# Norm factors refined on GpSimd, four PSUM banks for the slots, and a low half in three parts

### What does this kernel compute?

```python
x = x + jnp.tanh(g_xattn[0]) * _L0_xattn_ref(ctx_1024, _layernorm(x, axis=-1))
x = x + jnp.tanh(g_ffn[0]) * _L0_ffn_ref(_layernorm(x, axis=-1), ...)
...
def _L0_xattn_ref(enc_outputs, dec_outputs):
    a_t = jnp.einsum('bed,btd->bet', enc_outputs, dec_outputs)
    a_t = jax.nn.softmax(a_t, axis=-1)          # over the tokens t
    return jnp.einsum('bet,bed->btd', a_t, enc_outputs)
...
    logits = xt @ gate_w + gate_b
    idx = jnp.argmax(logits, axis=-1)           # one of 8 experts for each token
    all_out = jnp.einsum('td,edh->teh', xt, expert_w) + expert_b[None]
    sel = jnp.einsum('te,teh->th', jax.nn.one_hot(idx, 8), all_out)
    out = sel @ out_w + out_b
```

### What was edited?

Three parts. (1) VectorE computes only the reciprocal of the root for the second and third set; the Newton step and the offset are done on GpSimd, in two preparing and five dependent instructions, and GpSimd splits context tiles 2 and 3 after the norms and not between them. VectorE runs the low halves of groups 4 and 5 ahead of the first chunk's maximum, TensorE takes the second chunk of the tokens in halves and no longer waits for the sixth low half before the fourth chunk's high products. (2) The outputs of the slots rotate over four PSUM banks in place of two. (3) The low half of the last 65 rows of p is made in three parts, columns 0-255, 256-511 and 512-2047; the last one stands behind the first residual, and TensorE waits for it ahead of token tile 4, ScalarE ahead of the first expert weights.

```diff
-        O_BANKS = (5, 1)
+        O_BANKS = (5, 1, 2, 3)
...
+            def scale(g):
+
+                w = slice(*SETS[g])
+                m = 4 * g
+                pool.wait_ge(stat2_done, SETS[g][1])
+                nc.gpsimd.tensor_scalar(spread[:, w], stat2[:, w, 1], EPS, None, ALU.add).then_inc(spread_done, 1)
+                nc.gpsimd.tensor_scalar(centre[:, w], stat2[:, w, 0], -1.0, None, ALU.mult).then_inc(spread_done, 1)
+                pool.wait_ge(spread_done, 2 * g)
+                pool.wait_ge(rs_done, m + 1)
+                nc.gpsimd.tensor_tensor(newt[:, w], spread[:, w], rs[:, w], ALU.mult).then_inc(newt_done, 1)
+                pool.wait_ge(newt_done, 3 * g - 2)
+                nc.gpsimd.tensor_tensor(newt[:, w], newt[:, w], rs[:, w], ALU.mult).then_inc(newt_done, 1)
+                pool.wait_ge(newt_done, 3 * g - 1)
+                nc.gpsimd.tensor_scalar(newt[:, w], newt[:, w], -0.5, 1.5, ALU.mult, ALU.add).then_inc(newt_done, 1)
+                pool.wait_ge(newt_done, 3 * g)
+                nc.gpsimd.tensor_tensor(rs[:, w], newt[:, w], rs[:, w], ALU.mult).then_inc(rs_done, 3)
+                pool.wait_ge(rs_done, m + 4)
+                nc.gpsimd.tensor_tensor(nmr[:, w], centre[:, w], rs[:, w], ALU.mult).then_inc(nmr_done, 1)
...
             split_columns(1, P)
+            scale(1)
             norm_tiles(1)
-            pool.wait_ge(ctxT_loaded[1], 16)
-            split_columns(2, P)
-            split_columns(3, P)
+            scale(2)
             norm_tiles(2)
             norm_tiles(3)
-            for j in range(4, 8):
+            pool.wait_ge(ctxT_loaded[1], 16)
+            for j in range(2, 8):
                 split_columns(j, P)
...
             act.wait_ge(ctxn_ready, NS)
-            act.wait_ge(p_lo_ready, NS + 1)
-            act.wait_ge(p_lo_pool_ready, NF)
...
             y2T_out(0, 0)
+            act.wait_ge(p_lo_ready, NS + 2)
+            act.wait_ge(p_lo_pool_ready, NF)
             weight_high(0, 0, 0, 1)
...
             statistic(2 * XG)
-            scale(1)
+            inverse_root(1)
...
             group_low(0)
-            scale(2)
+            inverse_root(2)
             group_low(1)
...
+            group_low(4)
+            group_low(5)
             chunk_max(0)
-            for n in range(4, NG):
-                group_low(n)
+            group_low(6)
+            group_low(7)
             chunk_max(1)
...
-            prob_low(NF, REST, 0, slice(2 * P, T))
+            prob_low(NF, REST, 0, slice(2 * P, 4 * P))
...
-                bank = ps[:, O_BANKS[n % 2], :]
+                bank = ps[:, O_BANKS[n % 4], :]
...
             residual(0, 0)
+            prob_low(NF, REST, 0, slice(4 * P, T))
             residual_scale(0, 0)
...
-            first_high(0, 1)
+            first_half(1, 0)
+            first_half(1, 1)
             first_high(1, 1)
...
             first_low(0, 1)
-            pe.wait_ge(tr_lo_done, 6)
+            first_low(0, 2)
             first_high(0, 3)
-            first_low(0, 2)
             first_low(0, 3)
...
             attend(3, 1, range(11, NS))
+            pe.wait_ge(p_lo_ready, NS + 2)
             attend(4, 0, range(6))
...
-                if n >= 2:
-                    pe.wait_ge(o_done, n - 1)
+                if n >= 4:
+                    pe.wait_ge(o_done, n - 3)
```

More of the change, by code:

```diff
@@ L186, in bass_flamingo_gated_block @@
         newt = sb("newt", [P, NT], F32)
+        spread = sb("spread", [P, NT], F32)
+        centre = sb("centre", [P, NT], F32)
         nmr = sb("nmr", [P, NT], F32)
@@ L255, in bass_flamingo_gated_block @@
             "c_ready x1_done b6_done b2_done bsd_ready brs_done bnmr_ready")
+        spread_done, newt_done = sems("spread_done newt_done")
         y2_ready, y2T_ready, y2T_hi_done, y2T_lo_done = sems("y2_ready y2T_ready y2T_hi_done y2T_lo_done")
@@ L665, in group_low, with inverse_root @@
                 nc.vector.tensor_tensor(lo, src, hi, ALU.subtract).then_inc(tr_lo_done, 1)
+            def inverse_root(g):
+                dve.wait_ge(sd_ready, g + 1)
+                nc.vector.reciprocal(rs[:, slice(*SETS[g])], sd[:, slice(*SETS[g])]).then_inc(rs_done, 1)
             def scale(g):
@@ L670, in scale @@
                 m = 4 * g
-                dve.wait_ge(sd_ready, g + 1)
-                nc.vector.reciprocal(rs[:, w], sd[:, w]).then_inc(rs_done, 1)
+                inverse_root(g)
                 dve.wait_ge(rs_done, m + 1)
@@ L1075, in first_high, with first_half @@
                                          start=k == 0 and part is cT_hi, stop=False)
-            def first_half(h):
-                pe.wait_ge(tr_hi_done, h + 1)
+            def first_half(c, h):
+                pe.wait_ge(tr_hi_done, 2 * c + h + 1)
                 pe.wait_ge(cT_ready, 1)
@@ L1083, in first_half @@
                     for part in (cT_hi, cT_lo):
-                        nc.tensor.matmul(ps[:, 0, w], part[:, 0, k * P:(k + 1) * P], yT_hi[:, k, w],
+                        nc.tensor.matmul(ps[:, c, w], part[:, 0, k * P:(k + 1) * P], yT_hi[:, k, c * BANK + 2 * P * h:c * BANK + 2 * P * (h + 1)],
                                          start=h == 0 and k == 0 and part is cT_hi, stop=False)
@@ L1108, in _ @@
             transposes(1)
-            first_half(0)
-            first_half(1)
+            first_half(0, 0)
+            first_half(0, 1)
             first_high(1, 0)
@@ L1294, in slot_bias @@
             def slot_bias(n):
-                if n >= 2:
-                    pe.wait_ge(o_done, n - 1)
+                if n >= 4:
+                    pe.wait_ge(o_done, n - 3)
                 w = 2 * O if turns[n] < NP else O
-                nc.tensor.matmul(ps[:, O_BANKS[n % 2], 0:w], ones16[:, :], bias2[:, slot_columns(n)], start=True, stop=False)
+                nc.tensor.matmul(ps[:, O_BANKS[n % 4], 0:w], ones16[:, :], bias2[:, slot_columns(n)], start=True, stop=False)
             def slot_products(n):
@@ L1310, in slot_products @@
                             pe.wait_ge(fold_lo_done, NU)
-                        ins = nc.tensor.matmul(ps[:, O_BANKS[n % 2], 0:w], y2T[:, n % 4, part, k, :], other[:, k, columns],
+                        ins = nc.tensor.matmul(ps[:, O_BANKS[n % 4], 0:w], y2T[:, n % 4, part, k, :], other[:, k, columns],
                                                start=False, stop=m == 3 * KD - 1)
```

### What did one profiled run look like?

One profiled execution on the slowest core, in us unless ns is written; L12 is line 12 of the kernel. 1 busy time (PEld: TensorE's weight loads), 2 busy tenths in 40 slices (PEclk: granted clock), 3 DMA queues, 4 the chain that ended last, 5 costly groups with the idle time before them and its releaser, 6 DMA issues.

```text
span 214.0 us, 4966 instructions
## 1 busy us (share of the span) xinstructions
PE 197.3 (92%) x1518; PEld 140.9 (66%) x1518; DVE 165.1 (77%) x526; ACT 118.0 (55%) x186; POOL 141.5 (66%) x176
## 2 busy tenths in 40 slices
PE   0987999999999999989999999999999999999870
PEld 0844444444444445868889898999999889766640
DVE  1898599999999999776977776757667884877750
ACT  2369488888888888746235243333445335645310
POOL 2569969679877344904969788888788710277663
PEclk9999999999999999999999999999999999999996
DMA  5989999999100600010124132140413114477321
GB/s 158 371 264 348 303 252 266 281 267 260 60 0 0 196 0 0 3 62 0 28 75 126 47 128 83 69 123 26 122 50 121 56 53 124 109 218 198 110 77 39
DMA packets 24700, 27.11 MB, mean 127 GB/s; under 512 B 2644, under 2 KB 23080, under 8 KB 24682
## 3 DMA queue, kind: packets, MB, share of 16 engines
q1 hardware_dynamic: 22730, 22.40, 38.2%
q0 software_dynamic: 1680, 4.22, 5.4%
q10 hardware_dynamic: 272, 0.26, 0.4%
HBM read 12.65 MB, written 13.76 MB: 123 GB/s over the span
## 4 chain that ended last, share of the span: by engine, by line
PE 65%; DVE 22%; ACT 4%; issue 3%; DMA 2%; POOLq 1%; POOL 0%; SPq 0%; DVEq 0%; ACTq 0%
PE ps L1172 20%; PE ps L1059 19%; PE ps L1148 10%; PE ps L1311 6%; DVE p_lo L755 4%; DVE smax L735 4%; DVE stat L654 2%; DMA xr<-in_x_dram 2%; PE ps L1285 2%; PE ps L1074 2%; PE ps L1091 2%; PE ps L1182 2%; PE ps L1298 2%; DVE yT_lo L665 1%; ACT prob L537 1%
## 5 line engine op out<-in xcount | busy, mean ns | idle before, releaser
L1172 PE MATMUL ps<-cT_hi,p_hi 128*128 128x256 f16 x208 | 56.0, 272 | 0.8 <-DVE xr L845 0.8
L1172 PE MATMUL ps<-cT_hi,p_lo 128*128 128x256 f16 x194 | 52.8, 272 | 0.0
L1172 PE MATMUL ps<-cT_lo,p_hi 128*128 128x256 f16 x194 | 52.8, 272 | 0.0
L394 POOL TENSOR_TENSOR p_lo<-prob,p_hi 128x1024 f16<-128x1024 f32 (+1 forms) x12 | 25.5, 2127 | 17.2 <-ACT p_hi L542 17.2
L469 POOL TENSOR_SCALAR stage<-stage 128x512 f32<-128x512 f32 x16 | 23.9, 1493 | 17.6 <-ACT prob L570 10.0
L537 ACT ACTIVATE prob<-ps,nbias 128x2048 f32<-128x2048 f32 (+1 forms) x13 | 25.6, 1968 | 12.4 <-DVE nbias L738 8.7
L490 POOL DMA_INDIRECT out_dram<-p_lo x19 | 18.9, 993 | 20.0 <-DVE p_lo L978 17.1
L735 DVE TENSOR_REDUCE smax<-ps 128x1 f32<-128x2048 f32 (+1 forms) x12 | 27.5, 2289 | 2.4 <-PE ps L1091 2.1
L755 DVE TENSOR_TENSOR p_lo<-prob,p_hi 128x1024 f16<-128x1024 f32 (+2 forms) x14 | 28.4, 2029 | 1.1 <-ACT p_hi L542 1.1
L542 ACT ACTIVATE p_hi<-prob 128x2048 f16<-128x2048 f32 (+1 forms) x13 | 24.8, 1910 | 0.4
L1059 PE MATMUL ps<-yT_hi,cT_hi 128*128 128x512 f16 (+1 forms) x88 | 22.6, 379 | 0.1
(11 more groups left out here) (183 smaller groups left out, 456.7 us busy)
## 6 DMA issues: line engine op xcount, KB each, us to landing
sorted_rows<-empty SPq DMA_DIRECT2D x4, 2201.5 KB, 23.5
stage<-in_L_ffn_expert_w_t_dram SPq DMA_DIRECT2D x8, 512.0 KB, 4.1
p_lo<-sorted_rows SPq DMA_DIRECT2D x19, 129.5 KB, 2.3
xr<-in_x_dram SPq DMA_DIRECT2D x3, 512.0 KB, 6.4
ctx<-in_ctx_dram SPq DMA_DIRECT2D x1, 1536.0 KB
stage<-in_ctx_t_dram SPq DMA_DIRECT2D x1, 768.0 KB, 8.6
stage<-in_ctx_t_dram SPq DMA_DIRECT2D x1, 577.0 KB, 9.5
xr<-in_x_dram SPq DMA_DIRECT2D x2, 256.0 KB, 4.1
```

What stands on the lines that cost most here:

```text
L394: nc.gpsimd.tensor_tensor(p_lo[:, bass.ds(j, 1), POOL_T:T].rearrange("p a t -> p (a t)"), prob[:, b, POOL_T:T], p_hi[:, bass.ds(j, 1), POO ...
L1172: ins = nc.tensor.matmul(ps[:, C_BANKS[b], 0:D], left[0:right.shape[0], j, bass.ds(i * P, P)], right, start=j == 0 and m == 0, stop=j == N ...
```

### How fast was the old version?

| what | value |
|---|---|
| time, median of 3 runs (lowest to highest) | 216.74 us (216.37 to 216.76) |
| the profiled execution | 216.08 us, its span 214.0 us |
| busy share of TensorE, VectorE, ScalarE, GpSimd | 92%, 77%, 55%, 66% |
| TensorE busy in 5-17, 17-27, 27-68 us | 10.29, 9.34, 41.00 us |
| TensorE busy in 68-95, 95-120, 120-182 us | 26.21, 24.69, 61.85 us |
| TensorE busy in 182-192, 192-207 us | 9.84, 13.20 us |
| VectorE busy in 192-207 us | 11.49 us |
| TensorE's wait before the first products on the third set of tokens | 0.51 us, at 19.97 us |
| third set: root on ScalarE, offsets on VectorE | start 14.37 us, 15.65 us |
| last part of p_lo (65 rows x 1792) | 1.94 us, from 92.30 us |
| double slot, each of its two sums | 0.48 us |
| norm of a slot on VectorE | 0.46 us |
| first scores of the loop | 26.67 us |

### What did the forecast say?

The prediction took TensorE to bound the kernel nearly everywhere, so only its idle time or later start counts. Start +1.0, middle -0.5 and slots -1.6 gave -1.1 us: 215.6 us, from 214.1 to 217.2.

### Did it help?

The edit hardly moved the run time (+0.29%).

The changed kernel takes 217.24 us (median of 8 runs, 216.98 to 217.90), against 216.68 us (216.19 to 217.03) before on the same chip: ratio 1.0029, 95% interval 1.0015 to 1.0043. It is slower by 0.3 to 0.9 us, where 1.1 us less was forecast. The profiled execution was the slowest of its eight, with 217.90 us and a span of 216.1 us. 0.77 us of its distance to the profile before is no part of the change: a load of tokens arrived later, and the first set's offsets (the last step of its norm, on VectorE), which the change doesn't touch, start at 8.91 us in place of 8.14 us.

The account below looks back on a forecast made before the run.

Parts of the forecast that it names:

- The start: Up to the loop of the scores: the third set's transposes start about 1.5 us later, 0.5 us comes back; sum +1.0 us.
- the delay of the second set: Start: five dependent GpSimd steps of at least 0.3 us replace 0.8 us on VectorE; second set about 1.0 us later.
- a relieved VectorE: Start: VectorE, with less work, gives back the 0.5 us for which TensorE waited behind it at 19.97 us.
- sets the rest: Start: TensorE runs almost without a gap after 17.09 us up to the scores' loop, so the third set's transposes decide.
- The middle: First residual and second norm: only a quarter of p's 1.94 us part stays ahead of the residual; sum -0.5 us.
- The new wait for the second norm's transposes: Middle: the rest of p's part stands before the second norm's first scale; its transposes may wait up to 0.3 us.
- The slots: Slots: four banks remove TensorE's 1.8 us of waits; three periods give 0.9 us, the end 0.7; sum -1.6 us.
- VectorE was named as the limit: Slots: with the waits gone, VectorE's work for three slots, about 4.0 us with gaps, limits against a period of 4.3.

### Why was the prediction wrong?

**The main cause.** The kernel is slower because its first part costs more than the four banks give: alone, the first part (refining on GpSimd with the new orders) took 218.67 us, 2.1 us over the kernel before, and the banks alone 215.40 us, 1.0 us under it. Within that part it is GpSimd. With only the refining given back to VectorE, the changed kernel took 216.09 us, under the kernel before (ratio 0.9976 against 1.0029); with GpSimd's splits of two context tiles ahead of the third set's norms as well, 215.05 us (0.9932). So by the ratios the refining on GpSimd costs 1.1 us, and the late splits, once it is gone, 1.0 us. What is left of the change is a gain of 1.5 us, 1.0 us of it by the banks.

**The start, said to cost 1.0 us.** The refining on GpSimd was forecast to delay the transposes of the third set of tokens by 1.5 us; they start 1.86 us later, reckoned from the first set's offsets (a step ahead of the change). One GpSimd step took 0.3 us from start to start, as taken, and the third set added 0.5 us, as taken; the delay of the second set was undersized (1.34 us for 1.0), because the two preparing steps, 0.65 us up to the first dependent one, ran after the reciprocal was ready. Against it stood 0.5 us that a relieved VectorE was said to give back; 0.73 us came back. So the changed kernel enters the loop of the scores 1.1 us late, near the 1.0 us forecast, by two misses that cancel.

**The step that failed: the start of the third set's transposes "sets the rest".** The rest got longer too. The loop of the scores, which the sum left alone, took 58.0 us in place of 57.1 us, and that is most of the distance between the 1.0 us forecast for this part and the 2.1 us that it cost alone. GpSimd came out of the start with splits still to do and began its first low half of p 2.9 us after the loop's start, 1.9 us before. Before, GpSimd's low half started first: it took 2.1 us, and VectorE's ended 1.1 us after it, however long the two had overlapped. Now VectorE's started first, behind a small GpSimd operation, ended 1.1 us after that one, and GpSimd's low half, started meanwhile, took 3.1 us in place of 2.1 us. One step later the small low half of the context on VectorE fell under GpSimd's long operation, ended 0.3 us after it and took 2.2 us in place of 0.5 us; the row maximum behind it, and with it ScalarE's exponential, came late, and TensorE waited 0.6 us in a loop in which it had not waited. The Trainium skill, page "SBUF — State Buffer", section "Who interferes with whom", says that a VectorE instruction with two SBUF inputs contends with a GpSimd instruction that reads SBUF, and that "Issue order, not op shape, decides who blocks." The traces agree, with the durations and ends above: all of these operations read two SBUF tensors.

The backlog comes from the late splits and not from the refining steps alone: with the refining back on VectorE the loop still took 58.0 us, with the splits back too 57.1 us. Nor do the late splits do it alone: with them in the kernel before, GpSimd's first low half came as late from the first offsets (20.8 us, and 20.7 us with the refining back on VectorE), but the loop started 0.9 us later, GpSimd was 0.4 us ahead of VectorE, the loop took 57.2 us and the time didn't move (216.67 us, ratio 1.0000). What counts is how late GpSimd comes against the loop's start: in the changed kernel its first low half is 2.2 us later than before, reckoned from the first offsets, and the loop only 1.1 us. Which of the two starts first was not changed by itself, so the order as the cause of the long loop rests on the traces: three kernels with GpSimd behind took 58.0 us, five with it in time 57.1 to 57.2 us.

**The middle, said to bring 0.5 us.** Making p's last low half in parts cost 0.4 us alone (216.77 us, ratio 1.0020). The wait of 0.8 us for the first residual did go, as forecast. The new wait for the second norm's transposes was put at up to 0.3 us and was 0.7 us, with 0.2 us more for the logits: the 1.7 us part of p that now stands before the reciprocal made it start 1.2 us after the root was ready. The term was mis-sized so far that it changed its sign. The forecast also called the part left ahead of the residual a quarter; it is 256 of 1792 columns, a seventh. By the same count the part moved behind it is 1.7 of the 1.94 us, so the size that mattered could be had beforehand.

**The slots, said to bring 1.6 us.** They brought 1.0 us. The waits for the banks went, as forecast. VectorE was named as the limit, at 4.0 us for three slots in place of 4.3; its sums for the last double slots came 3.7 us apart, and it ended them 2.7 to 2.9 us sooner. The forecast left out GpSimd, which issues a store for each slot and needs 1.29 us for it, 0.99 us of work and 0.30 us between two, so 3.9 us for three. 19 slots take 18 such steps or 23.2 us from the first store to the last; the kernel before took 24.3 us, the changed one 23.4 us. So 1.1 us was all that could be won there, and the number stood in the profile before, in the store rows and their idle times.

**The sum.** From the traces, reckoned from the first set's offsets, the last store is issued 1.35 us later than before (203.01 for 201.66 us): 1.1 at the start, 0.9 in the loop, 0.3 in the middle, less 1.0 in the slots. The measured difference of the medians is 0.6 us, with an interval of 0.3 to 0.9. Some 0.3 us of the gap lies outside the span: in every execution of the two kernels with the refining on GpSimd the time is 1.7 to 1.9 us longer than the span, in every one of the others whose span is on record 2.0 to 2.3 us. Why is not known. The parts timed alone add up to 1.5 us, with intervals of some 0.4 to 0.6 us to either side. The sign and the order of the parts are shown; the half microsecond that is left is not explained beyond these spreads and the profiled run's being the slowest of its kind. The range of 214.1 to 217.2 us just missed the time; the way of the change it missed clearly.

### What carries over to other kernels?

Before work goes to another engine, find what that engine has to finish next, not only how long the work takes there: here seven steps on GpSimd, of 0.3 us each, delayed the chain, and two splits put behind the norms, together with orders that start the loop sooner, set GpSimd 1.0 us further behind the loop's start, which cost another 0.9 us in a loop that nobody had touched. When a wait is taken away, look at every engine that handles each unit, the one that issues the stores too, and take its smallest period times the number of units as the bound of the gain. Work that is moved out of one wait must be smaller than the slack of the place it moves to.

### What did the runs show that was not expected?

- The duration of two operations that VectorE and GpSimd run side by side depends on which starts first: low halves of 128x1024 took 1.3 to 1.5 us on VectorE and 3.1 us on GpSimd with VectorE ahead, 1.7 to 2.8 us and 2.1 us with GpSimd ahead, by starts only 0.1 to 1.5 us apart. The ends tell why: VectorE's ended 1.08 to 1.09 us after the GpSimd operation that was running when it started, a long or a short one, so what it takes over 1.1 us is waiting. A 128x256 operation of 0.5 us that started under a low half of GpSimd took 2.2 us, and ended 0.3 us after it.
- GpSimd's rate for indirect stores of 128 rows hardly depended on what released them: 1.29 us from start to start in most steps as long as work was there, 0.99 us of it counted as busy; a few steps of each profile took 1.3 to 1.4 us.
- Single profiles differ by more than the effect under study. The arrival of the first tokens moves by up to 0.8 us (first set's offsets at 8.07 to 8.91 us over the eight kernels), so that all were reckoned from an instruction ahead of the change. In the profile of the kernel with the refining on VectorE and the splits late, a load of sorted rows came late and one store with it, by 1.2 us; its loop is read from that profile, its end is not.
